# Mixture-of-experts block: token rows scattered to expert regions of DRAM batch by batch, in place of a sort that ends in gathers

### Which function is being tuned?

```python
x = x + ga * ssm_block(layernorm(x) * (1 + ca) + sa)       # scan over the 1,024 tokens of a batch
h = layernorm(x) * (1 + cb) + sb                           # 4 x 1024 x 128
gate_logits = einsum('btd,de->bte', h, Wg) + bg            # 8 experts
gate_scores = softmax(gate_logits)
top1_idx = argmax(gate_scores)
top1_mask = one_hot(top1_idx, 8)
top1_weight = sum(gate_scores * top1_mask, keepdims=True)
hid = silu(einsum('btd,edh->bteh', h, W1) + b1)            # 128 -> 512
o = einsum('bteh,ehd->bted', hid, W2) + b2                 # 512 -> 128
x = x + gb * (sum(o * top1_mask[..., None], axis=2) * top1_weight)
```

### What does the change do?

The DRAM tensor has a region of NTOK + 128 rows for each expert. In round r, POOL's `place(r - 2)` scatters a batch's rows by 8 indirect DMAs of 128 rows to expert base + rank. A row also holds its token number. Tiles are 128 consecutive rows of a region, loaded by plain DMAs of SyncE (SP) at a start row from a register. The first NA = 17 tiles are full tiles out of the counts of the first three batches, so they need `placed` of these alone; the other 22 need the last batch as well, and rows past an expert's end are filled with other rows and not written out. The tile loops are written out instead of being device loops.

```diff
-        rows = nc.dram_tensor("rows", (NTOK, ROW), F32).ap()
+        rows = nc.dram_tensor("rows", (NE * CAP, ROW), F32).ap()
...
+            def load_rows(j):
+                if j >= GROW:
+                    sp.wait_ge(outb_ready, j - GROW + 1)
+                r = sp.value_load(row0_i[0:1, j:j + 1], min_val=0, max_val=NE * CAP - P)
+                sp.dma_start(grow[j % GROW], rows[bass.ds(r, P), :]).then_inc(row_in[j % GROW], 16)
+            def fill_after(e):
+                r = sp.value_load(tot_i[0:1, e:e + 1], min_val=0, max_val=NE * CAP - P)
+                sp.dma_start(rows[bass.ds(r, P), :], pay[:, 0, :]).then_inc(filled, 16)
+            sp.wait_ge(list_a, 2)
+            sp.wait_ge(xc_ready, 2 * NG)
+            sp.wait_ge(z_ready, 2 * NG)
+            for g in range(NG - 1):
+                sp.wait_ge(placed[g], 16 * TPG)
+            for j in range(GROW):
+                load_rows(j)
+            sp.wait_ge(list_b, 1)
+            for e in range(NE):
+                fill_after(e)
+            for j in range(GROW, NA):
+                load_rows(j)
+            sp.wait_ge(list_b, 3)
+            sp.wait_ge(filled, 16 * NE)
+            sp.wait_ge(placed[NG - 1], 16 * TPG)
+            for j in range(NA, NT):
+                load_rows(j)
...
+            def place(g):
+                pool.wait_ge(dest_ready, g + 1)
+                pool.wait_ge(weight_ready, g + 1)
+                pool.wait_ge(h2_ready, 2 * g + 2)
+                if g == 0:
+                    pool.wait_ge(gb_out, 16 * NG)
+                for t in range(g * TPG, (g + 1) * TPG):
+                    nc.gpsimd.indirect_dma_start(rows, bass.IndirectOffsetOnAxis(ap=dest[:, t:t + 1], axis=0),
+                                                 pay[:, t, :], None).then_inc(placed[g], 16)
             for r in ROUNDS[1:-1]:
                 if there(r):
                     readout(r)
...
                 if there(r + 1):
                     s = residual(r + 1)
...
                 if there(r) and r > 0:
                     join(r)
...
+                if there(r - 2):
+                    place(r - 2)
                 if r == NG:
                     shift(r - 1)
-            def gather(j):
...
-            for j in range(GROW):
-                gather(j)
+            place(NG - 1)
...
             for j in range(NT):
+                pool.wait_ge(sidx_ready, j + 1)
                 pool.wait_ge(outb_ready, j + 1)
                 scatter(j)
-                if j + GROW < NT:
-                    gather(j + GROW)
...
-                i = nc.tensor.matmul(banks[4][:, 0:2 * NT], OB[:, t, :], OAv[:, t, :, :].rearrange("p v k -> p (v k)"),
-                                     start=(t == 0), stop=(t == TT - 1))
...
             def ranks(g):
...
-                for t in range(TPG):
-                    step(V.tensor_scalar(OB[:, g * TPG + t, :], iota_b[:, :], rmod[:, g % 2, t:t + 1], None, ALU.is_equal))
+                with whole_numbers():
+                    V.tensor_reduce(dest[:, ts], rk[:, :, :], AX_X, ALU.add).then_inc(dest_ready, 1)
...
             def finish(j):
                 dve.wait_ge(y_ps, j + 1)
+                V.scalar_tensor_tensor(sidx_i[:, j:j + 1], grow[j % GROW][:, TOK:TOK + 1].bitcast(I32), tok_bits[:, :],
+                                       skip_i[:, j:j + 1], ALU.bitwise_and, ALU.bitwise_or).then_inc(sidx_ready, 1)
```

More of the change, by code:

```diff
@@ L85, in adaln_block @@
     NT = TT + NE - 1
+    CAP = NTOK + P
+    EARLY_TT = TT - TPG
+    NA = EARLY_TT - NE + 1
+    NB = NT - NA
     HC = DH // P
@@ L88, in adaln_block @@
     TPH = TPG // 2
-    PAY = 2 * DM + 1
-    ROW = PAY + DM
+    X2, WGT, TOK, GB = DM, 2 * DM, 2 * DM + 1, 2 * DM + 2
+    ROW = GB + DM
     GROW = 8
@@ L93, in adaln_block @@
     WW = DH + HC
-    assert DM == P and 2 * NS == P and HALF == 512 and TPH == 4 and (NT - 7) % 8 == 0
+    assert DM == P and 2 * NS == P and HALF == 512 and TPH == 4 and NTOK & (NTOK - 1) == 0
     ctx = ExitStack()
@@ L202, in adaln_block @@
[L202 to L210, removed]
+        dest = sb("dest", [P, TT], I32)
+        cnt = sb("cnt", [P, NE])
@@ new lines, in adaln_block @@
+        full = sb("full", [P, NE])
+        fend = sb("fend", [P, NE + 1])
+        used = sb("used", [P, NE])
+        skip_e = sb("skip_e", [P, NE])
+        used_d = sb("used_d", [P, NE])
+        used_r = sb("used_r", [P, 1])
+        lstep = sb("lstep", [P, NE])
+        lend = sb("lend", [P, NE])
+        tot_d = sb("tot_d", [P, NE])
+        tot_i = sb("tot_i", [P, NE], I32)
+        ecmp = sb("ecmp", [P, NB, NE - 1])
+        eprod = sb("eprod", [P, NB, NE - 1])
+        rsum = sb("rsum", [P, NB])
@@ L211, in adaln_block @@
+        rowB = sb("rowB", [P, NB])
+        left = sb("left", [P, NB])
         etile_i = sb("etile_i", [P, NT], I32)
-        tokv = sb("tokv", [P, NT])
-        gidx = sb("gidx", [P, NT])
-        gidx_i = sb("gidx_i", [P, NT], I32)
+        row0_i = sb("row0_i", [P, NT], I32)
+        skip_i = sb("skip_i", [P, NT], I32)
         sidx_i = sb("sidx_i", [P, NT], I32)
-        padv = sb("padv", [P, NT])
+        tok_bits = sb("tok_bits", [P, 1], I32)
         lex = sb("lex", [P, 2, TPG, NE])
         lsum = sb("lsum", [P, 2, TPG])
-        hgf, gaf, xnf = (t[:, :, :, :].rearrange("p a b c -> p (a b c)") for t in (hg, gated, xn))
@@ L222, in adaln_block @@
-        hTf = hT[:, :, :].rearrange("p a b -> p (a b)")
-        grow = [f[:, i * ROW:(i + 1) * ROW] for f in (hgf, hTf) for i in range(GROW // 2)]
+        gaf, xnf = (t[:, :, :, :].rearrange("p a b c -> p (a b c)") for t in (gated, xn))
+        tabf = tabs[:, :, :].rearrange("p a b -> p (a b)")
+        grow = [tabf[:, i * ROW:(i + 1) * ROW] for i in range(GROW)]
         w1t = [gaf[:, i * WW:(i + 1) * WW] for i in range(2)]
@@ L240, in adaln_block @@
         gb_out = sem("gb_out")
-        rows_out = sem("rows_out")
+        filled = sem("filled")
+        placed = [sem(f"placed{g}") for g in range(NG)]
         pool_step, dve_step, act_step = sem("pool_step"), sem("dve_step"), sem("act_step")
@@ L345, in _ @@
             for g in range(NG):
-                sp.dma_start(rows[g * L:(g + 1) * L, PAY:ROW].rearrange("(t p) d -> p t d", p=P),
+                sp.dma_start(pay[:, g * TPG:(g + 1) * TPG, GB:ROW],
                              modb[:, g, 2, :].unsqueeze(1).broadcast_to([P, TPG, DM])).then_inc(gb_out, 16)
[L348 to L352, removed]
+            def load_rows(j):
[23 more added lines that the diff above has]
+                load_rows(j)
         @block.gpsimd
@@ L650, in _ @@
                     scale3(r - 1)
+                if there(r - 2):
+                    exponentials(r - 2)
                 if there(r + 2):
                     norm1(r + 2)
-                if there(r - 2):
-                    exponentials(r - 2)
             act.wait_ge(lex_ready, NG)
             nc.scalar.activation(warm[:, NG - 1:NG], eps[:, :], ACT.Silu)
[L659 to L662, removed]
@@ L664, in turn_tile, with silu_tile @@
             def turn_tile(j):
[L665 to L671, removed]
+                act.wait_ge(hTt_ps, j + 1)
+                nc.scalar.copy(hTt[j % 2][:, :], hTt_bank[j % 2][:, 0:P]).then_inc(hTt_ready, 1)
+            def silu_tile(j):
+                act.wait_ge(pre_ps, j + 1)
+                if j >= 2:
+                    act.wait_ge(y_ps, j - 1)
@@ L680, in act_tile @@
-            def act_tile(s, first=False, last=False):
-                if not last:
+            turn_tile(0)
+            for s in range(NT):
+                if s + 1 < NT:
                     turn_tile(s + 1)
[L683 to L690, removed]
@@ L691, in _ @@
-            for s in range(NT - 4, NT):
-                act_tile(Tile(0, s), last=s + 1 >= NT)
+                silu_tile(s)
         @block.tensor
@@ L862, in _, with turn_tile @@
-            i.then_inc(tok_ps, 1)
-            def turn_tile(j, first=False):
-                pe.wait_ge(row_in[j.mod8], 16 * (j.uses8 + 1))
-                if not first:
-                    pe.wait_ge(hTt_ready, j.val - 1)
-                nc.tensor.transpose(banks[j.mod2][:, 0:P], grow[j.mod8][:, 0:DM], ident[:, :]).then_inc(hTt_ps, 1)
-            def up(j, first=False):
-                pe.wait_ge(hTt_ready, j.val + 1)
-                pe.wait_ge(w1t_ready, j.val + 1)
-                if not first:
-                    pe.wait_ge(hid_ready, j.val - 1)
+            def turn_tile(j):
+                pe.wait_ge(row_in[j % GROW], 16 * (j // GROW + 1))
+                if j >= 2:
+                    pe.wait_ge(hTt_ready, j - 1)
+                nc.tensor.transpose(hTt_bank[j % 2][:, 0:P], grow[j % GROW][:, 0:DM], ident[:, :]).then_inc(hTt_ps, 1)
@@ L875, in up @@
+            def up(j):
+                pe.wait_ge(hTt_ready, j + 1)
+                pe.wait_ge(w1t_ready, j + 1)
+                if j >= 2:
+                    pe.wait_ge(hid_ready, j - 1)
                 for k in range(HC):
```

(222 more changed lines are left out.)

123 lines of the change are left out of this document (30 added, 93 removed).

### Where does the old version spend its time?

One profiled execution on the slowest core, in us unless ns is written; L12 is line 12 of the kernel. 1 busy time (PEld: TensorE's weight loads), 2 busy tenths in 40 slices (PEclk: granted clock), 3 DMA queues, 4 the chain that ended last, 5 costly groups with the idle time before them and its releaser, 6 DMA issues.

```text
span 237.1 us, 4194 instructions
## 1 busy us (share of the span) xinstructions
PE 166.8 (70%) x1059; PEld 137.1 (58%) x1060; DVE 147.0 (62%) x462; ACT 126.0 (53%) x392; POOL 138.8 (59%) x140
## 2 busy tenths in 40 slices
PE   0918499768566675660123999999999999989910
PEld 0505187257255454550122999998998888878810
DVE  3698992895999999789950244454544454444310
ACT  3494467863962554759500656566565555545500
POOL 6980264854757425714007577777777777777730
PEclk9999958797999689777555799999999999999975
DMA  4699700000039700321974523324333333334100
GB/s 124 158 313 336 226 0 1 0 3 0 1 90 164 105 0 1 110 69 66 297 173 115 151 76 112 96 84 107 102 98 89 91 110 96 89 104 108 33 4 0
DMA packets 23095, 23.13 MB, mean 98 GB/s; under 512 B 2960, under 2 KB 19526, under 8 KB 23080
## 3 DMA queue, kind: packets, MB, share of 16 engines
q1 hardware_dynamic: 19104, 12.77, 21.6%
q0 software_dynamic: 3744, 9.79, 14.8%
q10 hardware_dynamic: 232, 0.40, 0.6%
HBM read 14.54 MB, written 8.86 MB: 99 GB/s over the span
## 4 chain that ended last, share of the span: by engine, by line
DVE 26%; PE 25%; POOL 15%; issue 13%; DMA 7%; ACT 3%; POOLq 0%; DVEq 0%; SPq 0%; ACTq 0%
PE bank L892 7%; PE bank L876 7%; DVE state L1109 4%; POOL out_x L491 4%; POOL hg L486 4%; POOL hT L486 4%; DMA rows<-pay 3%; DVE st L951 3%; DVE OB L1190 3%; PE bank L755 2%; PE bank L757 2%; DVE drive L1104 2%; DMA hT<-rows,gidx_i 2%; DMA hg<-rows,gidx_i 1%; DVE gated L1122 1%
## 5 line engine op out<-in xcount | busy, mean ns | idle before, releaser
L673 ACT ACTIVATE xn<-bank,gated 128x128 f32<-128x128 f32 x156 | 44.6, 368 | 28.4 <-PE bank L876 28.4
L491 POOL DMA_INDIRECT out_x<-gated,sidx_i x39 | 40.1, 1027 | 14.4 <-issue 11.9
L892 PE MATMUL bank<-W2s,xn 128*128 x312 | 45.2, 288 | 0.0
L876 PE MATMUL bank<-gated 128*128 128x128 f32 x312 | 44.2, 287 | 0.0
L1299 DVE COPY gated<-W1s 128x516 f32 x39 | 19.3, 494 | 34.0 <-PE bank L876 20.5
L876 PEld LDWEIGHTS bank<-gated 128*128 128x128 f32 x312 | 39.5, 199 | 0.9 <-issue 0.4
L892 PEld LDWEIGHTS bank<-W2s,xn 128*128 128x128 f32 x312 | 37.7, 191 | 2.6
L486 POOL DMA_INDIRECT hg<-rows,gidx_i x20 | 19.9, 994 | 20.7 <-DMA rows<-pay 14.9
L420 POOL TENSOR_TENSOR tabs<-state,tabs 128x512 f32<-128x512 f32 x8 | 10.4, 1300 | 24.0 <-DVE state L1109 14.1
L666 ACT COPY gated<-bank 128x128 f32<-128x128 f32 x39 | 10.4, 267 | 23.9 <-PE bank L868 23.1
L486 POOL DMA_INDIRECT hT<-rows,gidx_i x19 | 18.8, 987 | 5.8 <-issue 5.2
(11 more groups left out here) (227 smaller groups left out, 316.1 us busy)
## 6 DMA issues: line engine op xcount, KB each, us to landing
rows<-pay SPq DMA_DIRECT2D x4, 1028.0 KB, 6.4
x<-in_L_attn_u SPq DMA_DIRECT2D x4, 512.0 KB, 5.4
W1s<-in_L_ffn_W SPq DMA_DIRECT2D x8, 256.0 KB, 6.2
W2s<-in_L_ffn_W SPq DMA_DIRECT2D x8, 256.0 KB, 6.0
rows<-modb SPq DMA_DIRECT2D x4, 512.0 KB, 9.9
out_x<-gated,sidx_i POOLq DMA_INDIRECT x39, 2.3
wm<-in_L_wmod ACTq DMA_DIRECT2D x1, 384.0 KB, 3.9
hg<-rows,gidx_i POOLq DMA_INDIRECT x20, 3.1
```

The source lines that it names most:

```text
L491: nc.gpsimd.indirect_dma_start(out_rows, bass.IndirectOffsetOnAxis(ap=sidx_i[:, j:j + 1], axis=0), outb[j % 4], None, bounds_check=NTOK - ...
L673: i = nc.scalar.activation(hid[j.mod2][:, k, :], banks[2 + j.mod2][:, k * P:(k + 1) * P], ACT.Silu, bias=w1t[j.mod2][:, DH + k:DH + k + 1])
L876: i = nc.tensor.matmul(banks[2 + j.mod2][:, k * P:(k + 1) * P], w1t[j.mod2][:, k * P:(k + 1) * P], hTt[j.mod2][:, :], start=True, stop=True)
L892: i = nc.tensor.matmul(banks[6 + j.mod2][:, 0:DM], hid[j.mod2][:, k, :], W2s[:, bass.ds(e, 1), k, :].rearrange("p o d -> p (o d)"), start= ...
```

### How fast was the old version?

| | |
|---|---|
| time, median of 3 (lowest to highest) | 237.85 us (237.51 to 239.08) |
| span of the profiled execution | 237.1 us |
| mean granted TensorE clock | 0.874 |
| PE, DVE, ACT, POOL busy | 166.8, 147.0, 126.0, 138.8 us |
| POOL busy in scatters (39) / gathers (20 + 19) | 40.1 / 19.9 + 18.8 us |
| PE busy from 115 to 125 us, of 10 us | 2.40 us |
| PE busy from 150 to 230 us, of 80 us | 73.90 us |

### What did the forecast say?

The prediction took POOL's queue to bound the expert stage from about 134 us, with PE setting the pace after the change. It summed 237.85 + 3 - 7 - 2 to about 231.5, lowered to 230.5 us, range 224 to 237.

### What happened to the run time?

Change in run time: +2.6%.

The changed kernel takes 243.03 us (median of 4 runs, 241.47 to 245.16) against 238.23 us for the kernel before in the same comparison: a ratio of 1.0255, with a 95% interval from 1.0206 to 1.0305. The ratio and its interval are of the fast runs alone, without the one of 245.16 us, and are not the quotient of the two medians, which is 1.020. The medians differ by 4.8 us; the forecast was 230.5 us, from 224 to 237.

The account below looks back on a forecast made before the run.

Parts of the forecast that it names:

- the price of this placing: Before the first expert tile: 8 indirect DMAs of 1.25 us, 10 us a batch on POOL; first product some 3 us later.
- From 134 us GpSimd bounds the expert stage of the kernel before, and without gathers PE sets a pace of 2.25 us a tile, a gain of 7 us.: Expert stage: POOL's gather and scatter cost 2.6 us a tile; without gathers 39 tiles take 88.5 us instead of 95.65.
- The end gives back about 2 us, as the scatters no longer lag.: End of the kernel, after the expert tiles: scatters no longer lag, giving back about 2 us.
- A placing is 8 DMAs of 1.25 us and begins at 82.4.: POOL, first batch: placing starts after the join that ends at 82.4, takes 10 us and ends at 92.5.
- The rival of the forecast: POOL's placing in the rounds: 1.6 us a DMA beside busy DVE, 8 us more, ending near 238.5; no separate chance given.
- The last batch's join ends near 103.: POOL, last batch: readout ends near 95.2 behind the first placing; some slack hides part, the join moves by about 4 us.
- The second batch's placing follows at once.: POOL, after the last batch's join near 103: second placing ends at 113, then a 2.5 us shift, the third at 126.
- Landing, the first load, a transpose and a copy take 6.5 us.: Between third placing and first product: landing 2.5 us, first plain load 3, transpose and copy 1.
- the 132.5 forecast: Start of the expert stage on PE: first product near 132.5 us, some 3 us later than 129.27.
- the sum 3 - 7 - 2: Whole kernel: first product 3 us later, expert stage 7 us shorter, end 2 us shorter, from 237.85 to about 231.5 us.
- The 1 us that it took off for the one-hot products in the rounds: DVE in the rounds: losing the one-hot products lowers the forecast from about 231.5 to 230.5 us.

### Why was the prediction wrong?

The main cause of the slowdown is that three batches' placing, 24 indirect DMAs of 1.26 us each, goes through GpSimd's queue ahead of the first expert tile. With these rows sent by plain DMAs of SyncE to fixed places (so without placing by expert), and with the waits, the loads and the tables of the tiles kept, the first expert product came 17.0 us earlier, counted from the third batch's join. Counted in the same way, the kernel before reached its first product after 49.35 us, that run after 43.85. So what the change removes there (the sort and the wait for the last batch's rows), with plain placing in its stead, is worth about 5.5 us, and the placing on GpSimd costs 17.0 more than plain placing. The rounds ahead gained 2.2 us (that join starts at 77.71 in place of 79.92), of which 2.0 us are VectorE's steps for the sort. The first product comes 17.0 - 5.5 - 2.2 = 9.3 us later, at 138.55 us against 129.27.

The step that failed is the price of this placing: the forecast had the first product some 3 us later, and it came 9.3 us later. The terms one by one:

- *From 134 us GpSimd bounds the expert stage of the kernel before, and without gathers PE sets a pace of 2.25 us a tile, a gain of 7 us.* The pace is right: a tile takes 2.24 us. The bound is right for the later tiles only: from the third tile to 177.66 us the tiles of before started 2.28 us apart on average, about PE's own pace, and from there to 220.46 us 2.68 apart. The forecast also counted to the end of the last tile but one (224.92 us); to the end of the last (226.15) the stage before lasts 96.9 us. After it lasts 90.9 and not the 88.5 forecast, so the gain is 6.0. Of what it lasts beyond 39 x 2.25 us, 1.2 us lie in the first two tiles (the first starts at 138.55 and the third at 144.21, as the stage begins at the half clock, 0.50 in the window from 131 to 139 us), 0.5 us at the ninth tile, whose rows come late, and 1.3 us in the last tile, which ends 3.55 us after its start.
- *The end gives back about 2 us, as the scatters no longer lag.* Wrong: from PE's last product to the end 11.0 us became 10.3, a gain of 0.7. The scatters had hardly lagged: the last one started 1.9 us after PE's end before and 1.7 after. The misread end of 224.92 shifts 1.2 us between this term and the one above and leaves their sum alone; the sum, 9 us forecast and 6.7 measured, falls short by what the stage takes beyond 88.5 us.
- *A placing is 8 DMAs of 1.25 us and begins at 82.4.* Right: 1.26 us, and 82.03. The rival of the forecast, that a DMA takes 1.6 us beside a busy VectorE, didn't come about: the three blocks took 11.0, 9.8 and 9.8 us, and most rows show 0.96 us and 0.30 of issue.
- *The last batch's join ends near 103.* This step failed by 3.3 us: it ends at 106.33. The readout's second half ended at 95.51, as forecast (95.2). But between the two lies a turn through PE, ACT and DVE. In the kernel before the first half of the last batch's readout was mixed on PE while DVE still scanned the second. Now both halves come out of GpSimd together, PE has had nothing to do from 86 to 93 us, and it begins to mix at a granted clock of 0.50: from 94.36 to 100.60 both halves, in place of about 1.9 us for each. The Trainium skill's page "TensorE: Matmul & The Clock Gate", in its part on the clock gate, says that an idle PE drops to 1.2 GHz; the trace agrees, with 1.00 in the same window before and 0.50 after the idle time.
- *The second batch's placing follows at once.* This failed by 1.75 us: it began at 108.08, that much behind the join. It needs that batch's weights, whose exponentials stand on ACT behind the late last batch's squares; DVE had the weights at 107.3.
- *Landing, the first load, a transpose and a copy take 6.5 us.* They took 7.5 (131.05 to 138.55), 1.0 more. The first product stands behind the second tile's transpose in PE's order, and that tile's load was issued about 1.1 us after the first's.

The first product was thus 6 us later than the 132.5 forecast, and the sum 3 - 7 - 2 became 9.3 - 6.0 - 0.7, a loss. (The forecast's own sum is 231.85 us and not 231.5. The 1 us that it took off for the one-hot products in the rounds was there, 2.0 us, and is contained in the 9.3.) The mechanism, GpSimd's placing on the way to the first tile and its queue no longer the limit behind it, was named. The mis-sized term is the wait for the first tile's rows: its price was taken from the queue alone, with the slack of the other engines as they were in the old order. That the price has two branches was shown by leaving out one batch's placing: without the first batch's, the first product came 8.9 us earlier, and without the second's only 2.65, although both take 10 us of the queue. The order in the queue was not it: with the first batch's placing moved behind the last batch's join, that join came in its old place, and the first product 0.6 us earlier.

Two microseconds stay open: the medians differ by 4.8 us and the profiled executions by 2.6. The profiled execution after was its kernel's shortest and that of before, judged by its span, near its longest; no trace shows the other executions.

### What carries over to other kernels?

When a bulk phase (sort, then gather) is spread over the rounds ahead of it, price the engine that takes the work, instruction by instruction in its queue, and not the work that goes away: 24 indirect DMAs at 1.26 us cost more (17.0 us here) than the sort and the wait that they replaced gave back (5.5 us). Then ask what stands behind each of them: a slice of another engine's chain that waits comes back later, in a burst, and on a PE that has gone to its lower clock in the meantime. An engine's queue that is relieved in one stage (here two DMAs a tile became one) gives only what the next engine's pace allows.

### What did the runs show of the hardware?

- The row of an indirect DMA on POOL is not its transfer. The third batch's last one is busy for 0.96 us from 130.09, and the chain of waits has the rows landed 2.77 us after that start. The Trainium skill's "Perfetto Trace Analysis", section "Summary: the profiler window per engine type", says that such a row ends when the descriptors are made and hides the movement; the trace agrees, with 1.8 us between the two ends.
- Plain DMAs with a start row from a register cost SP about 1.1 to 1.3 us each in its own queue: in the changed kernel eight loads and eight fills (rows written past the experts' ends) keep it busy from 133.96 to the ninth tile's load at 153.12, for which PE waited 0.23 us. The chain of waits that ended last runs through these issues. With the rows placed by plain DMAs of SP the ninth load went out at 136.94, 19.3 us after the first (117.64), and landed 7.20 us later: the last batch's rows, one DMA of 1,544 KB, had been issued 1.5 us ahead of it, and the DMA engines were busy throughout from 136 to 142 us (shares of 1.02 and 1.04). PE waited 5.54 us for it.
